# Position rows and type rows of an embedding: from one-hot products and a vector add to two accumulating gathers a tile

## Chip, cores and metric

The kernel runs on one core of a Trainium2 chip. The time is the device time of one execution in microseconds (us), the median of several runs. Inside the core, TensorE (PE), VectorE (DVE), ScalarE (ACT) and GpSimd (POOL) each run an instruction stream of their own and meet only at semaphores; SyncE (SP) issues transfers. An indirect transfer (a gather) is issued by POOL.

## The reference, cut to what matters

16 sequences of 128 tokens, hidden width 192, 12 heads. An embedding with a layer norm, an attention block with a residual, and a mixture of three causal attentions with a residual. Only the first line concerns the change:

```
x = word_emb[input_ids] + type_emb[token_type_ids] + pos_emb[position_ids]
mean, var = mean(x), mean((x - mean)**2)
h = (x - mean) * rsqrt(var + EPS) * gamma + beta
h = h + attn(layernorm(h));  h = h + ffn(layernorm(h))
```

The tables hold 30522 (word), 128 (position) and 2 (type) rows of 192 float32 numbers, 768 bytes each. The type ids are all 1 and the position ids run from 0 to 127 in each sequence, but the kernel reads both from its inputs.

## The kernel before

The 2048 tokens are 16 tiles (T = 16) of 128 tokens, one token a partition. The first phase (embedding, both norms, first attention) is a software pipeline written out by hand: `steps` runs 22 steps s = 0 to 21, and in step s each engine works at up to seven stages, each on another tile. Stage 0 embeds tile s, stage 1 normalises tile s-1 again and makes q, k and v, stage 2 forms the norms of the q and k of tile s-2, stages 3 to 6 are the attention of tiles s-3 to s-6. The order inside a step is fixed for each engine by its own `stages` function, and every engine takes its instructions strictly in that order. The second phase, from about 190 us, is the feed-forward part; it has no embedding in it.

Names that the text uses. `word` holds the gathered rows of all tiles. DVE builds `onehot` (L844: row of position ids compared with the partition number), forms `emb_a` (L849: word row plus type id times the difference of the type rows); PE multiplies `onehot` with the position table, split in three bfloat16 parts (`pos_rows`, L1143), and DVE adds the product (`emb_b`, L855), takes its mean and variance (`st1`, `mv1`) and centres it. For stage 0 POOL then makes `ve1`, `rs1` (`rstd`, L455 and L457), and DVE the embedded row `h0` (L870, printed as h). For stage 1 POOL makes `ve2`, `rs2` on the same two lines. For stage 2 POOL squares q and k (`sq`, L462), DVE sums (`ssq` L888, `ssc`), ACT makes a first guess (`seed`, L589), and POOL refines it in nine small instructions that begin with `nwt_u` (L466) and end with `rnk` (L484). For stage 3 DVE makes `unit` (L896) and POOL `unit_lo` (L494, L495, output qks). `h1t` (L918) is the residual of stage 6, `oa` (L911) the output of stage 5.

POOL's order in a step is: `sq`; `ve2`, `rs2`; nine of `nwt_u` to `rnk`; `vaug`; `ve1`, `rs1`; two of `unit_lo`; in steps 0 and 1 some masks; then the gathers that the table `LATER_WORDS` gives to this step. Eight gathers are issued before step 0, the other eight in steps 0, 1, 3, 4, 5 and 6 (1, 2, 2, 1, 1, 1). Between two of its stages POOL has nothing else.

Of the kernel before, what the change touches and what calls it, by code (L numbers as in the profile page):

```python
# [26 lines left out]
P = 128  # L27
# [6 lines left out]
def block_kernel(nc, word_ids, type_ids, pos_ids, word_emb, pos_emb, type_emb, gamma, beta,  # L34
# [27 lines left out]
    with ctx:  # L62
# [56 lines left out]
        onehot = two("onehot", [P, P], BF16)  # L119
        emb_a = two("emb_a", [P, C])  # L120
        emb_b = two("emb_b", [P, C])
# [47 lines left out]
        s_tabs = sem("tables_loaded")  # L169
# [10 lines left out]
        s_tb = sem("tables_added")  # L180
        s_pp = sem("position_parts")
# [6 lines left out]
        s_word = [sem(f"word_rows_{i}") for i in range(LO + 1)]  # L188
        s_oh = sem("onehot_built")
        s_pos = sem("pos_rows_out")  # L190
# [55 lines left out]
        q0_raw = [pos_row_i[0:HD, 2 * P * i:2 * P * (i + 1)].bitcast(F32) for i in range(2)]  # L246
# [155 lines left out]
        def _(pool):  # L402
            pool.iota(iota_p[:], pattern=[[0, 1]], base=0, channel_multiplier=1,
                      allow_small_or_imprecise_dtypes=True).then_inc(s_pc, 1)
            pool.memset(ident[:], 0.0).then_inc(s_pc, 1)
            pool.wait_ge(s_pc, 2)
# [3 lines left out]
            pool.wait_ge(s_ids, 16)  # L410

            def gather(t):
                pool.indirect_dma_start(  # L413
                    word[:, t, :], None, word_emb,
                    bass.IndirectOffsetOnAxis(ids_w[:, t:t + 1].bitcast(U32), 0)).then_inc(s_word[min(t, LO)], 16)
# [5 lines left out]
            pool.wait_ge(s_pc, 4)  # L421
            pool.affine_select(out=own_pos[:], in_=own_pos[:], compare_op=ALU.is_ge, fill=0.0, base=0,
                               pattern=[[-L, NPOS]], channel_multiplier=1).then_inc(s_pc, 1)
            pool.wait_ge(s_pc, 5)
# [74 lines left out]
            def stages(s, b, on):  # L499
# [9 lines left out]
                if on(0):  # L509
                    wait(pool, s_e1, 4 * s + 4)  # L510
                    rstd(ve1[b], rs1[b], mv1[b], eps[:, 2:3], s_ln1, s)
                if on(3):
                    unit_lo(s - 3, 1 - b)
                if isinstance(s, int) and s < LO:
                    if s == 0:
                        mask_rows(0)
                        causal_mask()
                    if s == 1:
                        mask_rows(1)
                    for t in LATER_WORDS[s]:  # L520
                        gather(t)
                if isinstance(s, int) and s == T + 2:
# [31 lines left out]
        def _(act):  # L554
            act.dma_start(pos_tab[:], pos_emb).then_inc(s_tabs, 16)
            act.dma_start(ids_t[:], type_ids).then_inc(s_tabs, 16)
# [114 lines left out]
            def p_qkcopy(u, b):  # L671
# [12 lines left out]
                act.activation(q0_raw[b], pQ[b][0:HD, 0, 0:2 * P], ACT.Copy).then_inc(q_qe, 1)  # L684
# [76 lines left out]
        def _(dve):  # L761
# [10 lines left out]
            dve.wait_ge(s_pc, 3)  # L772
# [35 lines left out]
            dve.wait_ge(s_tabs, 64)  # L808
            dve.tensor_tensor(type_diff[:], type_tab[:, 1, :], type_tab[:, 0, :], ALU.subtract).then_inc(s_tb, 1)
            dve.tensor_tensor(pos_tab0[:], pos_tab[:], type_tab[:, 0, :], ALU.add).then_inc(s_tb, 1)  # L810
            dve.tensor_copy(type_f[:], ids_t[:]).then_inc(s_tb, 1)
            dve.wait_ge(s_tb, 2)
            dve.tensor_copy(pos_parts[:, 0, :], pos_tab0[:]).then_inc(s_pp, 1)
            dve.wait_ge(s_pp, 1)
            dve.tensor_tensor(pos_rest[:, 0, :], pos_tab0[:], pos_parts[:, 0, :], ALU.subtract).then_inc(s_pp, 1)
            dve.wait_ge(s_pp, 2)
            dve.tensor_copy(pos_parts[:, 1, :], pos_rest[:, 0, :]).then_inc(s_pp, 1)
            dve.wait_ge(s_pp, 3)
            dve.tensor_tensor(pos_parts[:, 2, :], pos_rest[:, 0, :], pos_parts[:, 1, :], ALU.subtract).then_inc(s_pp, 1)

# [21 lines left out]
            def build_onehot(t, b):  # L842
                wait(dve, s_pos, t - 1)
                dve.tensor_scalar(onehot[b][:], pos_row_i[:, bass.ts(t, P)], iota_p[:, 0:1], None, ALU.is_equal).then_inc(s_oh, 1)  # L844

            def embed(t, b):
                if isinstance(t, int) and t < LO:
                    dve.wait_ge(s_word[t], 16)
                dve.scalar_tensor_tensor(emb_a[b][:], type_diff[:], type_f[:, bass.ds(t, 1)],  # L849
# [601 lines left out]
```

## Time and profile before

| | us |
|---|---|
| median of 3 runs (282.56 to 282.61) | 282.59 |
| the profiled execution | 283.24 |
| its span, first to last instruction | 281.50 |
| POOL busy | 132.3 |
| DVE busy | 188.6 |
| PE busy | 241.2 |

The span lies 1.74 us under the time of its own execution; what lies around it is not in the rows. The profiled execution took 0.65 us more than the median.

### The profile page before, as it was taken

The page shows a single profiled execution, that of the slowest core. Times are in us where ns is not written, and L with a number is a line of the kernel's source. Part 1 is how long each engine was busy: PE and PEld are TensorE (multiplying, and loading weights), DVE is VectorE, ACT ScalarE, POOL GpSimd, SP SyncE. Part 2 cuts the span into 40 slices and gives each one's busy share as a digit, 9 for nine tenths or more (in the row PEclk, how much of TensorE's full clock was granted, in tenths as well). Part 3 has the DMA queues.
Part 4 walks back from the last instruction along what each step waited for, and adds up shares of the span by engine and source line. Part 5 has one row for each costly group of instructions (what it writes and reads, how often), then busy time and mean ns, then how long its engine had stood idle before and what let it go on. Part 6 is the DMA issues. An engine that isn't in the chain of part 4 may idle for free.

```text
span 281.5 us, 7145 instructions
## 1 busy us (share of the span) xinstructions
PE 241.2 (86%) x2471; PEld 177.2 (63%) x2471; DVE 188.6 (67%) x538; ACT 164.8 (59%) x461; POOL 132.3 (47%) x332
## 2 busy tenths in 40 slices
PE   4448685999899999999999888799898877999985
PEld 4335464655556656566656555557788866888874
DVE  7653667688888888888875744125657537678772
ACT  1001233577887777787777765303988883665650
POOL 5777687688766678666675435012232210000000
PEclk9857977999999999999999999999999999799999
DMA  6931000000100000000000000000000000001011
GB/s 214 243 71 31 0 12 18 14 17 15 30 16 17 5 13 14 16 16 16 15 5 14 16 16 17 16 14 0 2 1 2 0 1 2 0 30 56 30 58 56
DMA packets 8763, 8.00 MB, mean 28 GB/s; under 512 B 2707, under 2 KB 8151, under 8 KB 8600
## 3 DMA queue, kind: packets, MB, share of 16 engines
q1 hardware_dynamic: 7240, 5.66, 7.0%
q0 software_dynamic: 768, 1.57, 2.1%
q10 hardware_dynamic: 720, 0.31, 0.5%
q8 instruction: 20, 0.33, 0.5%
q14 instruction: 15, 0.12, 0.2%
HBM read 4.40 MB, written 1.57 MB: 21 GB/s over the span
## 4 chain that ended last, share of the span: by engine, by line
PE 40%; POOL 19%; DVE 19%; issue 10%; ACT 7%; DMA 3%; ACTq 1%; POOLq 0%; DVEq 0%
PE psC L1131 4%; PE psA L1235 4%; PE psT L1369 4%; POOL rs L457 3%; DMA lscale<-in_logit_scale 3%; PE psB L1176 3%; DVE h L870 2%; PE psT L1316 2%; DVE ssq L888 2%; PE psD L1226 2%; PE psS L1339 2%; PE psT L1202 2%; DVE oa L911 2%; PE psT L1360 2%; PE psS L1185 2%
## 5 line engine op out<-in xcount | busy, mean ns | idle before, releaser
L903 DVE TENSOR_REDUCE nmx<-psS 128x4 f16<-128x512 f32 x48 | 33.1, 689 | 12.1 <-PE psS L1185 10.4
L617 ACT ACTIVATE et<-psT 128x512 f32<-128x512 f32 x48 | 28.6, 597 | 6.3 <-PE psT L1203 6.1
L607 ACT ACTIVATE qkt<-psB 128x512 f16<-128x512 f16 x48 | 28.3, 590 | 5.5 <-PE psB L1176 5.4
L1161 PE MATMUL psC<-wi_f,xt 128*128 128x384 f32 x64 | 26.9, 546 | 0.0
L457 POOL TENSOR_TENSOR rs<-ve,minus_half 128x1 f32<-128x1 f32 x32 | 19.9, 622 | 2.5
L1213 PE MATMUL psD<-et,vaug 128*32 128x128 f32 x384 | 20.4, 285 | 0.3 <-ACT et L617 0.3
L1131 PE MATMUL psT<-keep_in,ident_h 128*128 128x128 f16 x172 | 16.7, 278 | 3.6 <-DVE ident_b L774 3.6
L1185 PE MATMUL psS<-qkt 64*128 64x128 f16 x192 | 13.8, 223 | 6.6 <-ACT qkt L607 5.2
L1176 PE MATMUL psB<-ident_h,qks 128*128 128x128 f16 x192 | 19.1, 222 | 0.0
L413 POOL DMA_INDIRECT word<-in_word_emb,ids_w x16 | 16.4, 1028 | 5.3 <-issue 3.8
L1202 PE MATMUL psT<-nmt,mm_lhs 64*128 64x128 f16 x192 | 16.8, 221 | 1.7 <-ACT et L617 1.7
L1131 PEld LDWEIGHTS psT<-keep_in,ident_h 128*128 128x128 f16 x172 | 15.6, 130 | 3.9 <-issue 3.7
L870 DVE SCALAR_TENSOR_TENSOR h<-nrg,rs,beta_b 128x192 f32<-128x192 f32 x16 | 10.6, 664 | 10.7 <-POOL rs L457 10.5
L1131 PE MATMUL psC<-keep_in,ident_h 128*128 128x128 f16 (+1 forms) x151 | 16.7, 261 | 0.0
L1185 PEld LDWEIGHTS psS<-qkt 64*128 64x128 f16 x192 | 5.5, 94 | 17.6 <-ACT qkt L607 14.2
L1203 PE MATMUL psT<-qkt 48*128 48x128 f16 x192 | 16.4, 217 | 0.0
L1161 PEld LDWEIGHTS psC<-wi_f,xt 128*128 128x128 f32 x64 | 11.9, 207 | 6.9 <-ACT xt L571 1.9
L533 POOL TENSOR_TENSOR p_rw<-p_rl,wg_b 128x192 f32<-128x192 f32 x8 | 4.8, 599 | 24.1 <-ACT p_rl L700 24.1
L466 POOL TENSOR_TENSOR nwt_u<-ssc,seed 128x24 f32<-128x24 f32 x16 | 3.8, 235 | 24.9 <-ACT seed L589 24.9
L602 ACT ACTIVATE qks<-unit 128x384 f16<-128x384 f32 x32 | 15.1, 530 | 0.0
L1143 PE MATMUL psA<-pos_parts,onehot 128*128 128x192 bf16 x48 | 7.1, 260 | 9.3 <-DVE onehot L844 8.7
L1202 PEld LDWEIGHTS psT<-nmt,mm_lhs 64*128 64x128 f16 x192 | 8.5, 94 | 10.2 <-issue 9.7
(222 smaller groups left out, 692.9 us busy)
## 6 DMA issues: line engine op xcount, KB each, us to landing
hb<-h1t SPq DMA_DIRECT2D x16, 96.0 KB
out<-qkf SPq DMA_DIRECT2D x8, 192.0 KB, 2.0
pos_row_i<-in_pos_ids SPq DMA_DIRECT2D x1, 1024.0 KB
wi_f<-in_w_in SPq DMA_DIRECT2D x1, 288.0 KB
word<-in_word_emb,ids_w POOLq DMA_INDIRECT x16, 3.2
type_tab<-in_type_emb SPq DMA_DIRECT2D x1, 192.0 KB
w_f<-in_w_qk SPq DMA_DIRECT2D x1, 192.0 KB
wi_f<-in_w_in SPq DMA_DIRECT2D x1, 144.0 KB
```

The source lines that it names most:

```text
L413: pool.indirect_dma_start(word[:, t, :], None, word_emb, bass.IndirectOffsetOnAxis(ids_w[:, t:t + 1].bitcast(U32), 0)).then_inc(s_word[min ...
L457: pool.tensor_tensor(rs[:], ve[:], minus_half[:, 0:1], ALU.pow).then_inc(s_own, 1)
L607: act.activation(qkt[b][:, g, :, :].rearrange("p a n -> p (a n)"), trb, ACT.Copy).then_inc(s_qkt, 1)
L617: act.activation(et[b][:, 2 * g:2 * g + 2, :, :].rearrange("q j p c -> q p j c"), psT[:, :, 0:2 * P].rearrange("q p (j c) -> q p j c", j=2 ...
L903: dve.tensor_reduce(dst, psS[:, :, 0:2 * P].rearrange("q p (j c) -> q p j c", j=2), AX.X, ALU.max, negate=True).then_inc(s_mx, 1)
L1131: pe.matmul(bank[:, 0:width], ident_h[:], keep_in[:, 0:width], start=True, stop=True)
L1161: m = pe.matmul(psC[:, 0:2 * C], xt[b][:, c, :], wi_f[:, c, 0:2 * C], start=(c == 0), stop=(c == 1))
L1176: m = pe.transpose(trb[:, i * P:(i + 1) * P], qks[b][:, h0_:h0_ + 2, :].rearrange("p h x -> p (h x)"), ident_h[:])
L1185: m = pe.matmul(psS[:, p, j * P:(j + 1) * P], qkt[b][r, g, j, :], qkt[b][r, g, 2 + j, :], start=True, stop=True)
L1202: pe.matmul(o, mm_lhs[r, 2 * g + j, :], nmt[b][r, :], start=True, stop=False)
L1203: m = pe.matmul(o, qkt[b][rs, g, 2 + j, :], qkt[b][rs, g, j, :], start=False, stop=True)
L1213: m = pe.matmul(pvt[SLOT * i:SLOT * (i + 1), g * P:(g + 1) * P], vaug[b][:, HG * g + i, :], et[b][:, 2 * g + j, p, :], start=True, stop=True)
```

## The change

The one-hot, the table broadcast over partitions, the products and DVE's two additions are gone, and so are the transfers that fed them (the position ids broadcast to all partitions, both type rows, the position table). For each tile POOL now issues three gathers into the same 768 bytes of each partition: the word rows, then the position rows and then the type rows, the last two with an addition done in the transfer (`compute_op=ALU.add`). Each of these two waits on POOL until the one before it for that tile has landed. DVE takes its statistics straight from `word`, once the type rows of the tile have landed.

```diff
         def _(sp):
             sp.dma_start(ids_w[:], word_ids).then_inc(s_ids, 16)
-            sp.dma_start(pos_row_i[:], pos_ids.partition_broadcast(P)).then_inc(s_tabs, 16)
-            sp.dma_start(type_tab[:].rearrange("p a c -> p (a c)"),
-                         type_emb.rearrange("a c -> (a c)").partition_broadcast(P)).then_inc(s_tabs, 16)
+            sp.dma_start(ids_p[:], pos_ids).then_inc(s_idx, 16)
+            sp.dma_start(ids_t[:], type_ids).then_inc(s_idx, 16)
...
+            def add_rows(table, ids, t, behind, done):
+                pool.wait_ge(behind, 16)
+                pool.indirect_dma_start(word[:, t, :], None, table,
+                                        bass.IndirectOffsetOnAxis(ids[:, t:t + 1].bitcast(U32), 0),
+                                        compute_op=ALU.add).then_inc(done, 16)
+
+            def add_pos(t):
+                add_rows(pos_emb, ids_p, t, s_word[t], s_ps[t])
+
+            def add_type(t):
+                add_rows(type_emb, ids_t, t, s_ps[t], s_pt[t])
...
-            for t in range(2):
+            for t in range(3):
                 gather(t)
+            pool.wait_ge(s_idx, 32)
+            add_pos(0)
...
-            for t in range(2, 8):
+            add_type(0)
+            for t in range(3, 6):
                 gather(t)
-            LATER_WORDS = ((8,), (9, 10), (), (11, 12), (13,), (14,), (15,), ())
+            add_pos(1)
+            add_pos(2)
+            add_type(1)
+            LATER_WORDS = ((6, 7), (8, 9), (10, 11), (12, 13), (14, 15))
...
                     for t in LATER_WORDS[s]:
                         gather(t)
+                if s + 3 < T:
+                    add_pos(s + 3)
+                if s + 2 < T:
+                    add_type(s + 2)
...
             def embed_stats(t, b):
-                wait(dve, s_e1, 4 * t + 2)
-                dve.bn_stats(st1[b][:], emb_b[b][:]).then_inc(s_e1, 1)
-                wait(dve, s_e1, 4 * t + 3)
+                dve.wait_ge(s_pt[t], 16)
+                dve.bn_stats(st1[b][:], word[:, t, :]).then_inc(s_e1, 1)
+                wait(dve, s_e1, 2 * t + 1)
                 dve.bn_aggr(mv1[b][:], st1[b][:]).then_inc(s_e1, 1)
...
             def stages(s, b, on):
-                if on(0):
-                    build_onehot(s, b)
-                    embed(s, b)
...
-                if on(0):
-                    embed_rows(s, b)
...
-                if on(0):
-                    pos_rows(s, b)
```

Smaller edits go with it: the iota for the one-hot goes, the second phase's `q0_raw` gets memory of its own instead of borrowing that of the position ids, and the setup of the split position table (seven DVE instructions, L809 to L819) goes.

Where the instructions stand on POOL. The first place is ahead of step 0 (from the first gather to the first `rstd`). Before (L413 is a word gather):

```order
L413 DMA word<-in_word_emb,ids_w 128x192 [waits ids_loaded]
L413 DMA word<-in_word_emb,ids_w 128x192
L420 MEMSET own_pos 128x8
L422 AFFINE_SELECT own_pos<-own_pos 128x8 [waits pool_constants]
L425 AFFINE_SELECT own_pos<-own_pos 128x8 [waits pool_constants]
L413 DMA word<-in_word_emb,ids_w 128x192 x6
L455 TENSOR_TENSOR ve<-mv,eps 128x1 [waits embed_dve,weights_zeroed]
```

And now (L395 is a word gather, L402 an accumulating one):

```order
L395 DMA word<-in_word_emb,ids_w 128x192 x2
L402 DMA word<-in_pos_emb,ids_p 128x192 [waits word_rows_0,other_ids_loaded]
L418 MEMSET own_pos 128x8
L420 AFFINE_SELECT own_pos<-own_pos 128x8 [waits pool_constants]
L423 AFFINE_SELECT own_pos<-own_pos 128x8 [waits pool_constants]
L402 DMA word<-in_type_emb,ids_t 128x192 [waits position_rows_0]
L395 DMA word<-in_word_emb,ids_w 128x192 x3
L402 DMA word<-in_pos_emb,ids_p 128x192 [waits word_rows_1]
L402 DMA word<-in_pos_emb,ids_p 128x192 [waits word_rows_2]
L402 DMA word<-in_type_emb,ids_t 128x192 [waits position_rows_1]
L458 TENSOR_TENSOR ve<-mv,eps 128x1 [waits embed_dve,weights_zeroed]
```

Eight gathers stood here and eleven stand here now, and three of them have a landing to wait for with everything behind them.

The second place is POOL at the end of step 3 and the start of step 4, with `unit_lo` (two rows), the transfers, and `sq` behind them. Now:

```order
L497 TENSOR_TENSOR qks<-unit,qks 128x12x16 [waits unit_hi]
L498 TENSOR_TENSOR qks<-unit,qks 128x12x16
L395 DMA word<-in_word_emb,ids_w 128x192 x2
L402 DMA word<-in_pos_emb,ids_p 128x192 [waits word_rows_6]
L402 DMA word<-in_type_emb,ids_t 128x192 [waits position_rows_5]
L465 TENSOR_TENSOR sq<-qkf 128x384 [waits square_sums,qk_copied]
```

Before:

```order
L494 TENSOR_TENSOR qks<-unit,qks 128x12x16 [waits unit_hi]
L495 TENSOR_TENSOR qks<-unit,qks 128x12x16
L413 DMA word<-in_word_emb,ids_w 128x192 x2
L462 TENSOR_TENSOR sq<-qkf 128x384 [waits square_sums,qk_copied]
```

Two transfers have become four between the same neighbours. Counted over the steps, the transfers on POOL are now 4 in each of steps 0 to 4, 2 in each of steps 5 to 12, and 1 in step 13 (with the 11 ahead of step 0, 48 in all); before they were 1, 2, 0, 2, 1, 1, 1 in steps 0 to 6 and none later (with 8 ahead, 16).

## Rows read from the trace of the kernel before

**Rows 1.** The page: busy time of each engine over the span.

```profile
PE 241.2 (86%) x2471; PEld 177.2 (63%) x2471; DVE 188.6 (67%) x538; ACT 164.8 (59%) x461; POOL 132.3 (47%) x332
```

**Rows 2.** Stretches: length, busy of PE, PEld, DVE, ACT, POOL; clock; DMA.

```profile
14.20:28.10 13.90, 9.01 (x58) 7.01 (x58) 6.38 (x23) 1.73 (x5) 10.93 (x22) 0.61 0.23 50
81.30:139.60 58.30, 56.09 (x667) 35.18 (x669) 49.20 (x134) 45.28 (x106) 40.47 (x119) 1.00 0.05 14
```

**Rows 3.** Chain that ended last, a step without gathers: start, us, what.

```profile
119.22 0.37 DVE oa L911
...
121.50 0.36 DVE h1t L918
121.86 0.47 DVE ssq L888
...
122.96 0.24 POOL nwt_u L466
```

**Rows 4.** Timeline of POOL, same step: start, us, instruction, idle before it.

```profile
114.62 0.23 POOL L466 TENSOR_TENSOR nwt_u<-ssc,seed 128x24 f32<-128x24 f32 x1 [1.90 <-ACT seed L589]
...
118.80 0.66 POOL L495 TENSOR_TENSOR qks<-unit,qks 128x192 f16<-128x192 f32 x1
...
119.42 0.82 POOL L462 TENSOR_TENSOR sq<-qkf 128x384 f32<-128x384 f32 x1
```

**Rows 5.** Timeline of POOL, a step with one gather (step 6).

```profile
63.93 0.23 POOL L466 TENSOR_TENSOR nwt_u<-ssc,seed 128x24 f32<-128x24 f32 x1 [0.93 <-ACT seed L589]
...
68.79 1.08 POOL L413 DMA_INDIRECT word<-in_word_emb,ids_w  x1 [0.17 <-issue]
69.90 0.84 POOL L462 TENSOR_TENSOR sq<-qkf 128x384 f32<-128x384 f32 x1
...
72.80 0.23 POOL L466 TENSOR_TENSOR nwt_u<-ssc,seed 128x24 f32<-128x24 f32 x1 [0.93 <-ACT seed L589]
```

**Rows 6.** Timeline of POOL, steps 2 to 4.

```profile
26.00 0.84 POOL L462 TENSOR_TENSOR sq<-qkf 128x384 f32<-128x384 f32 x1
...
28.09 0.24 POOL L466 TENSOR_TENSOR nwt_u<-ssc,seed 128x24 f32<-128x24 f32 x1 [0.46 <-ACT seed L589]
...
30.81 0.55 POOL L457 TENSOR_TENSOR rs<-ve,minus_half 128x1 f32<-128x1 f32 x1
...
39.98 1.09 POOL L413 DMA_INDIRECT word<-in_word_emb,ids_w  x1 [0.17 <-issue]
...
42.38 0.84 POOL L462 TENSOR_TENSOR sq<-qkf 128x384 f32<-128x384 f32 x1
...
54.81 0.24 POOL L466 TENSOR_TENSOR nwt_u<-ssc,seed 128x24 f32<-128x24 f32 x1 [1.50 <-ACT seed L589]
```

**Rows 7.** Timeline of DVE, the step with one gather.

```profile
69.98 0.98 DVE L849 SCALAR_TENSOR_TENSOR emb_a<-type_diff,type_f,word 128x192 f32<-128x192 f32 x1
```

**Rows 8.** The tile word: ns least, median, most; us to landing.

```profile
L413 POOL DMA_INDIRECT word<-in_word_emb,ids_w x16: 942/1014/1263, 3.1 to 68.8; - x16
L849 DVE SCALAR_TENSOR_TENSOR emb_a<-type_diff,type_f,word x16: 404/406/983, 12.1 to 136.9; 128x192 f32<-128x192 f32 x16
...
DMA to landing us min/median/max: 2.6/3.2/8.2
```

**Rows 9.** Transfers in the first 20 us: total; the gathers' median landing.

```profile
DMA packets 3955, 3.67 MB, mean 184 GB/s; under 512 B 2273, under 2 KB 3493, under 8 KB 3826
...
word<-in_word_emb,ids_w POOLq DMA_INDIRECT x9, 6.5
```

**Rows 10.** Timeline of POOL, the start.

```profile
14.18 0.35 POOL L455 TENSOR_TENSOR ve<-mv,eps 128x1 f32<-128x1 f32 x1 [0.30 <-DVE mv L861]
...
17.73 1.01 POOL L413 DMA_INDIRECT word<-in_word_emb,ids_w  x1 [0.17 <-issue]
18.78 0.20 POOL L455 TENSOR_TENSOR ve<-mv,eps 128x1 f32<-128x1 f32 x1
...
23.71 1.01 POOL L413 DMA_INDIRECT word<-in_word_emb,ids_w  x1 [0.40 <-issue]
```

More of the change, by code:

```diff
@@ L187, in block_kernel @@
         s_w2l = sem("w2_low")
-        s_word = [sem(f"word_rows_{i}") for i in range(LO + 1)]
-        s_oh = sem("onehot_built")
-        s_pos = sem("pos_rows_out")
+        s_idx = sem("other_ids_loaded")
+        s_word = [sem(f"word_rows_{i}") for i in range(T)]
+        s_ps = [sem(f"position_rows_{i}") for i in range(T)]
+        s_pt = [sem(f"type_rows_{i}") for i in range(T)]
         s_e1 = sem("embed_dve")
@@ L244, in block_kernel @@
         k_bd = sb("k_bd", [P, U, 3, 2 * P])
-        q0_raw = [pos_row_i[0:HD, 2 * P * i:2 * P * (i + 1)].bitcast(F32) for i in range(2)]
+        q0_raw = two("q0_raw", [HD, 2 * P])
         v_all = word[:].rearrange("p t c -> p (t c)").rearrange("p (k d) -> p k d", d=HD)
@@ L412, in gather, with rows_of @@
[L412 to L415, printed above, removed]
-            for t in range(2):
+            def rows_of(dst, table, ids, t, done):
+                pool.indirect_dma_start(dst, None, table, bass.IndirectOffsetOnAxis(ids[:, t:t + 1].bitcast(U32), 0)).then_inc(done, 16)
+            def gather(t):
+                rows_of(word[:, t, :], word_emb, ids_w, t, s_word[t])
@@ L509, in stages @@
                 if on(0):
-                    wait(pool, s_e1, 4 * s + 4)
+                    wait(pool, s_e1, 2 * s + 2)
                     rstd(ve1[b], rs1[b], mv1[b], eps[:, 2:3], s_ln1, s)
@@ L683, in p_qkcopy @@
                 wait(act, q_cv, 2 * (u - 1))
[L684 removed]
+                act.activation(q0_raw[b][:], pQ[b][0:HD, 0, 0:2 * P], ACT.Copy).then_inc(q_qe, 1)
                 act.activation(q[0:HD, :], pQ[b][0:HD, 0, 0:2 * P], ACT.Identity, bias=conv_c[:, 3:4], scale=conv_c[:, 1:2]).then_inc(q_qe, 1)
@@ L840, in w2_setup @@
                 dve.tensor_tensor(w2_lo[:], w2_f[:], w2_hi[:].bitcast(F32), ALU.subtract).then_inc(s_w2l, 1)
[L842 to L849, printed above, removed]
-                                         word[:, bass.ds(t, 1), :].rearrange("p a c -> p (a c)"), ALU.mult, ALU.add).then_inc(s_e1, 1)
-            def embed_rows(t, b):
-                wait(dve, s_e1, 4 * t + 1)
-                wait(dve, s_pos, t + 1)
-                dve.tensor_tensor(emb_b[b][:], emb_a[b][:], psA[:, 0:C], ALU.add).then_inc(s_e1, 1)
             def embed_stats(t, b):
-                wait(dve, s_e1, 4 * t + 2)
-                dve.bn_stats(st1[b][:], emb_b[b][:]).then_inc(s_e1, 1)
-                wait(dve, s_e1, 4 * t + 3)
+                dve.wait_ge(s_pt[t], 16)
+                dve.bn_stats(st1[b][:], word[:, t, :]).then_inc(s_e1, 1)
+                wait(dve, s_e1, 2 * t + 1)
                 dve.bn_aggr(mv1[b][:], st1[b][:]).then_inc(s_e1, 1)
             def centre(t, b):
-                wait(dve, s_e1, 4 * t + 4)
-                dve.scalar_tensor_tensor(nrg[b][:], emb_b[b][:], mv1[b][:, 0:1], gamma_b[:], ALU.subtract, ALU.mult).then_inc(s_aff, 1)
+                wait(dve, s_e1, 2 * t + 2)
+                dve.scalar_tensor_tensor(nrg[b][:], word[:, t, :], mv1[b][:, 0:1], gamma_b[:], ALU.subtract, ALU.mult).then_inc(s_aff, 1)
             def normalise(t, b):
@@ L959, in stages @@
                         w2_setup()
-            steps(dve, stages, T, LAST, lambda: dve.wait_ge(s_word[LO], 16 * (T - LO)))
+            steps(dve, stages, T, LAST)
             def p_stats(u, b):
@@ L1131, in keep_warm @@
                     pe.matmul(bank[:, 0:width], ident_h[:], keep_in[:, 0:width], start=True, stop=True)
-            pe.wait_ge(s_pc, 3)
+            pe.wait_ge(s_pc, 2)
             pe.wait_ge(s_id, 3)
             keep_warm(psT[:, 0, :], 60)
-            pe.wait_ge(s_pp, 4)
-            def pos_rows(t, b):
-                wait(pe, s_oh, t + 1)
-                wait(pe, s_h1, t - 5)
-                wait(pe, s_v, t - 1)
-                for k in range(3):
-                    m = pe.matmul(psA[:, 0:C], onehot[b][:], pos_parts[:, k, :], start=(k == 0), stop=(k == 2))
-                m.then_inc(s_pos, 1)
             def x_transpose(t, b):
                 wait(pe, s_xn, t + 1)
-                wait(pe, s_e1, 4 * (t + 1) + 2 if not isinstance(t, int) else 4 * min(t + 1, T - 1) + 2)
+                wait(pe, s_v, t)
                 wait(pe, s_h1, t - 4)
```

47 lines of the change are left out of this document (9 added, 38 removed).

## The prediction

> **What bounds the kernel now.** I read the page first. PE is busy for 86% of the span, DVE 67%, POOL 47% [rows 1]: by that alone POOL has room for 32 more transfers of about 1 us. But the change adds to POOL only in the first 130 us, so I read that stretch by its own rows. In seven steps without gathers, 81.3 to 139.6 us, POOL is busy for 40.5 of 58.3 us, and PE for 56.1, 8.0 a step [rows 2]. The chain of work that ended last goes round once a step, 8.33 us, and passes through several engines: `oa` on DVE, transposes and projection on PE, `h1t`, then `ssq` on DVE, `seed` on ACT, and from `nwt_u` on through POOL back to DVE [rows 3]. So POOL is not full, but it is on the loop: its `nwt_u` waits 1.90 us for `seed` [rows 4], and `seed` hangs on `sq`, POOL's own first instruction of the step, by way of `ssq`. Whatever POOL does between `unit_lo` and `sq` has only the room between the end of `sq` (120.24) and the start of `ssq` (121.86) to hide in [rows 3, 4]. That is 1.6 us, and exactly there the change puts its transfers.
>
> **What one transfer costs.** A word gather holds POOL for 1.01 us in the median, 0.94 to 1.26 [rows 8]. As a block, from the first transfer's start to the next instruction, one takes 1.11 us (68.79 to 69.90) [rows 5] and two take 2.40 (39.98 to 42.38) [rows 6], so each further one 1.3, and four 5.0 (2.40 + 2 x 1.3).
>
> An accumulating gather is not in the trace. Bounds: not below 0.94, since it still makes 128 descriptors of one row for the same tile. At most twice the 1.01, if reading the destination costs as much again. I take the word gather's 1.3 a piece: same form, rows and bytes, and nothing in the rows prices the destination's read. Both ends stay in the range.
>
> The Trainium skill ("DMA: Bandwidth & Descriptors", Anatomy of one DMA — SWDGE (gpsimd) path) puts the sequencer's dispatch of a POOL transfer at about 50 ns and calls descriptor generation small; its fit, 2.0 us plus bytes over 436e3, estimates 2.2 us to landing for our 98,304 bytes. The trace disagrees with both, 1.01 us of POOL and a landing of 2.6 at least; by the page's figures the 32 transfers would hold POOL for a few us in all and the time would not rise, which is the third rival below.
>
> **Start, up to step 0 on POOL.** Removed: 1.31 MB of transfers (1024 + 192 + 96 KB) of 3.67 MB in the first 20 us [rows 9], PE's and DVE's table work. Added: waits for landings in POOL's own stream. Gathers there land after 6.5 us in the median [rows 9], in the quiet part after 3.2, never under 2.6 [rows 8]. With a third of the bytes gone I take 5.0. Then: word rows of tile 0 issued at 3.1 [rows 8], landed 8.1; position rows issued 8.1, landed 13.1; type rows issued 13.1. Behind that stand three word gathers (14.4, 15.7, 17.0) and two position gathers (18.3, 19.6); the type rows of tile 1 wait until the position rows of 18.3 have landed, 3.2 later, 21.5, and end at 22.6. Only then comes the first `ve1`. Before it came at 14.18 [rows 10]: **+8.4**. DVE is covered (type rows of tile 0 are there at 18.1, statistics take about a microsecond). With landings of 2.6 the same walk gives 19.3 (+5.1), with 6.5 it gives 25.6 (+11.4).
>
> **Steps 0 to 4, four transfers each.** Here the chain goes through POOL almost all the time, so I lay the old durations end to end and put blocks of 5.0 in.
> - Step 0: first `ve1` to first transfer 3.55 (14.18 to 17.73) [rows 10], block 5.0: next `ve2` at 31.2 (before 18.78).
> - Step 1: `ve2` to first transfer 4.93 (18.78 to 23.71) [rows 10], block 5.0: `sq` at 41.1 (before 26.00) [rows 6].
> - Step 2: `sq` to the end of `rs1` 5.36 (26.00 to 31.36) [rows 6], 0.17 idle ahead of a transfer, block 5.0: `sq` at 51.6. From `sq` to `nwt_u`, through DVE and ACT, 2.09 (26.00 to 28.09) [rows 6]: 53.7.
> - Steps 3 and 4: `nwt_u` to first transfer 4.86 (63.93 to 68.79) [rows 5], block 5.0, 2.09: 11.95 each, so 65.7 and 77.6. Before, this `nwt_u` came at 54.81 [rows 6]: **+22.8** in all, of it 14.4 in these five steps.
>
> **Steps 5 to 12, two transfers each.** `nwt_u` to the transfer is 4.86 in the gather step, and 5.0 in the later steps (114.62 to the end of L495 at 119.46, and 0.17) [rows 4, 5]; I take 5.0. Then 2.40 and 2.09: **9.5 a step**. The same stretch took 54.81 to 122.96 before, 68.15 us [rows 3, 6]; eight steps of 9.5 take 76.0: **+7.9**. PE's 8.0 a step then fits in 9.5.
>
> What DVE loses (a stretch here: with a transfer beside it `emb_a` took 0.98 against a median of 0.41 [rows 7, 8]; that cost is gone with `emb_a`) and what PE loses (three matmuls a step) buys nothing where POOL sets the pace. The cover of these savings is gone only in steps 13 to 15, with one or no transfer. Step 13 would need 5.0 + 1.11 + 2.09 = 8.2 on POOL, and PE's 8.0 is the floor; I put 8.1 against 8.33 for each of the three, **-0.6**. Steps 16 to 21 and the second phase do not change; the shift stays.
>
> **Sum.** 8.4 + 14.4 + 7.9 - 0.6 = +30.1. Against the profiled execution's own 283.24 this is 313.3; against the median, 0.65 lower, **312.7 us**. The measurement tells about 0.2% (0.6 us) from no change.
>
> **Rivals.**
> 1. *The accumulating gather costs POOL more than the plain one.* For it: it must read a second source; against it: nothing measured. Each 0.1 us adds 3.2 over 32 transfers, nearly all in the path. With 1.5 in place of 1.01: +16, 328; with twice the cost: +32, 345. If landings are slower too, the two serial waits at the start add up to 3. I give it 25%, mostly at its lower end.
> 2. *POOL's slack takes more than I allow.* The step with one gather took 8.87 (63.93 to 72.80) [rows 5], only 0.54 over 8.33, though its block is 1.1 long. If each added transfer cost 0.54 and not up to 1.3, and the start 5.1: 32 x 0.54 + 5.1 = 22, 305; with slack used twice as well in steps 3 and 4, 297. Against: the 1.6 us of room is there once a step and the first transfer has taken most of it. 12%.
> 3. *The other side: an indirect transfer's span on POOL is only queueing, and later work flows past it.* Place: between `unit_lo` and `sq`. Then DVE's and PE's relief decides: steps 5 to 15 at 8.1, so 9.12 falls to about 8.3 and the later ones gain 0.23 each (together 4), and the start shrinks by 0.6 as three landings of 3.2 after 3.1 are ready ahead of 14.18: 278. It decides if a transfer holds POOL for under 0.5 us. Against: `sq` followed the gather's end within 0.1 us in both rows [rows 5, 6]. 3%.
> 4. *PE's clock.* From 14.2 to 28.1 us, PE busy 9.0 of 13.9, the granted clock was 0.61 (a mix of 1.2 and 2.4 GHz), and 1.00 in the dense stretch [rows 2]. With steps of 12 us the ramp is looser. If some steps after step 4 ran at 1.2 GHz, 8.0 us of PE would pass 9.5: each such step up to +4, two of them 320. 5%.
>
> The forecast itself, POOL as the pace with a transfer of about 1.0 us, has 54%; its own range is 306 to 321 (the start's two ends, and 9.35 to 9.8 a step). No change within 0.2% has 1%. Range for 8 in 10: **304 to 333**, to the lower half of rival 1 above, and part of rival 2 below. Faster 0.03 (rival 3), same 0.01, slower 0.96.
>
> **What would show it.** In the profile after: POOL busy up by about 32 (132 to 164); `ve1` of tile 0 at about 22.6; blocks of four transfers of 5.0 in steps 0 to 4; `nwt_u` to `nwt_u` 9.5 in steps 5 to 12 with next to no idle ahead of `nwt_u` beyond the 0.4 to 0.6 of ssq and seed that `ve2`, `rs2` do not fill; the chain of these steps running through POOL's transfers and `sq`, DVE's share smaller; about 8.1 in steps 13 to 15; the second phase as long as now. Wrong would be: an accumulating gather clearly over 1.1 us (rival 1), steps near 8.5 (rival 2), or `sq` starting before the transfer's end (rival 3).

## The result and the profile after

The changed kernel takes 333.99 us (median of 4 runs, 333.47 to 334.89) against 282.57 for the kernel before beside it: ratio 1.182, 95% interval 1.180 to 1.185. That is 51 us slower, where 30 were forecast, and 1.0 us above the top of the stated range. The profiled execution took 333.79, with a span of 332.1. The ratios are taken over fast executions, those within 1.5% of the fastest of the same kernel; this leaves out one single execution, of experiment 12.

The page after, to be held against [rows 1]:

```profile
span 332.1 us, 6991 instructions
PE 246.1 (74%) x2423; PEld 178.2 (54%) x2423; DVE 171.7 (52%) x483; ACT 164.1 (49%) x461; POOL 182.7 (55%) x363
POOL 40%; PE 28%; issue 10%; DVE 9%; ACT 8%; DMA 4%; POOLq 0%; DVEq 0%; ACTq 0%
```

POOL is busy for 50 us more (132.3 to 182.7), DVE for 17 less, and the first entry of the chain that ended last is POOL with 40%. POOL's busy share has still only risen to 55%: the page's average hides that POOL has nothing to do in the second phase.

The tile `word` after, to be held against [rows 8] (ns least, median, most; first and last start; then us to landing):

```profile
L395 POOL DMA_INDIRECT word<-in_word_emb,ids_w x16: 942/986/1433, 4.8 to 81.1; - x16
L402 POOL DMA_INDIRECT word<-in_pos_emb,ids_p x16: 1552/1621/1661, 10.6 to 167.5; - x16
L402 POOL DMA_INDIRECT word<-in_type_emb,ids_t x16: 1542/1566/1848, 14.5 to 178.2; - x16
...
DMA to landing us min/median/max: 2.6/3.5/5.0
```

A word gather costs POOL what it did, 0.99 us. An accumulating one, that is one that adds to what lies in its destination, costs **1.6**, not the 1.0 that I had taken.

One of the steps 5 to 12 on POOL's timeline (start, us, instruction, idle before it), against [rows 4, 5]:

```profile
109.27 0.23 POOL L469 TENSOR_TENSOR nwt_u<-ssc,seed 128x24 f32<-128x24 f32 x1 [0.46 <-ACT seed L595]
...
114.48 1.65 POOL L402 DMA_INDIRECT word<-in_pos_emb,ids_p  x1 [0.18 <-issue]
116.43 1.56 POOL L402 DMA_INDIRECT word<-in_type_emb,ids_t  x1 [0.30 <-issue]
117.43 1.44 POOL L465 TENSOR_TENSOR sq<-qkf 128x384 f32<-128x384 f32 x1
...
120.12 0.23 POOL L469 TENSOR_TENSOR nwt_u<-ssc,seed 128x24 f32<-128x24 f32 x1 [0.46 <-ACT seed L595]
```

`sq` is shown to start at 117.43, while the transfer ahead of it ends at 117.99, but it also lasts 1.44 instead of 0.83, and so ends 0.88 after the transfer: I read this as an instruction that is taken early and waits until the transfer lets go. From the start of the last accumulating transfer to where `sq` would have started at its usual length, it is 1.61 us; from one accumulating transfer to the next 1.95 here, and 1.85 to 1.95 elsewhere. `nwt_u`, which waited 1.90 us for `seed` before, waits 0.46.

The chain of one such step shows the new loop: POOL, one sum on DVE, one guess on ACT, POOL again (start, us, what). Nothing of PE is left in it, against [rows 3], and DVE's `ssq`, which had stood behind `h1t`, now waits 1.33 us for POOL's `sq`:

```profile
93.13 1.65 POOL word L402
94.78 0.30 issue
95.08 1.56 POOL word L402
96.64 0.88 POOL sq L465
97.54 0.56 DVE ssq L866
98.13 0.23 DVE ssc L869
98.38 0.32 ACT seed L595
98.77 0.24 POOL nwt_u L469
```

The start on POOL, against [rows 10]:

```profile
4.83 1.21 POOL L395 DMA_INDIRECT word<-in_word_emb,ids_w  x1 [3.28 <-DMA ids_w<-in_word_ids]
...
10.62 1.59 POOL L402 DMA_INDIRECT word<-in_pos_emb,ids_p  x1 [2.07 <-DMA word<-in_word_emb,ids_w]
...
14.52 1.58 POOL L402 DMA_INDIRECT word<-in_type_emb,ids_t  x1 [1.67 <-DMA word<-in_pos_emb,ids_p]
...
24.96 0.77 POOL L458 TENSOR_TENSOR ve<-mv,eps 128x1 f32<-128x1 f32 x1
```

The word ids arrive 1.7 us later than before, POOL stands for 2.07 and 1.67 us until transfers have landed (their data is in place and the semaphore is raised), and the first `ve1` comes some 11 us late: the transfer ahead of it ends at 25.5, and it is done at 25.7.

Where the 50.6 us between the two profiled executions arise, by the starts of `nwt_u` and the first `ve1` (of step 5, 54.81 before and 88.00 now, and so on):

| stretch | before | after | more | forecast |
|---|---|---|---|---|
| up to the first `ve1` (now the end of the transfer ahead of it) | 14.2 | 25.5 | 11.3 | 8.4 |
| from there to `nwt_u` of step 5 (54.81; 88.00) | 40.6 | 62.5 | 21.9 | 14.4 |
| steps 5 to 12 (to 122.96; 173.16) | 68.15 | 85.16 | 17.0 | 7.9 |
| steps 13 to 15 (to 147.96; 198.90) | 25.0 | 25.7 | 0.7 | -0.6 |
| the rest | 133.5 | 133.2 | -0.3 | 0 |

### The profile page after: what moved, and what is told of

Same layout as the page of the kernel before. It is cut to its first block, busy times and chain, and to the rows that moved or that the text cites. A ratio compares the mean times of both kernels' runs of the same rounds, so it can differ in the third digit from the quotient of the medians.

```text
span 332.1 us, 6991 instructions
## 1 busy us (share of the span) xinstructions
PE 246.1 (74%) x2423; PEld 178.2 (54%) x2423; DVE 171.7 (52%) x483; ACT 164.1 (49%) x461; POOL 182.7 (55%) x363
## 3 DMA queue, kind: packets, MB, share of 16 engines
HBM read 6.21 MB, written 1.57 MB: 23 GB/s over the span
## 4 chain that ended last, share of the span: by engine, by line
POOL 40%; PE 28%; issue 10%; DVE 9%; ACT 8%; DMA 4%; POOLq 0%; DVEq 0%; ACTq 0%
POOL word L402 14%; POOL word L395 4%; PE psC L1103 3%; PE psT L1330 3%; POOL sq L465 3%; PE psT L1277 3%; POOL rs L460 2%; DVE ssq L866 2%; PE psS L1300 2%; POOL qks L498 2%; PE psA L1198 2%; POOL qks L497 2%; DMA word<-in_word_emb,ids_w 2%; PE psB L1139 1%; PE psT L1321 1%
## 5 line engine op out<-in xcount | busy, mean ns | idle before, releaser
L1114 PE MATMUL psA<-ident,xn 128*128 128x128 f32 x32 | 8.1, 344 | 38.9 <-DVE xn L861 38.9
L1124 PE MATMUL psC<-wi_f,xt 128*128 128x384 f32 x64 | 33.4, 657 | 0.0
L402 POOL DMA_INDIRECT word<-in_pos_emb,ids_p x16 | 25.9, 1617 | 5.6 <-issue 3.5
L866 DVE TENSOR_REDUCE ssq<-sq 128x24 f32<-128x384 f32 x16 | 8.8, 550 | 38.8 <-POOL sq L465 38.8
L402 POOL DMA_INDIRECT word<-in_type_emb,ids_t x16 | 25.4, 1586 | 6.1 <-issue 4.1
L1114 PEld LDWEIGHTS psA<-ident,xn 128*128 128x128 f32 x32 | 4.0, 174 | 39.4 <-DVE xn L861 39.4
L595 ACT ACTIVATE seed<-ssc,seed_bias 128x24 f32<-128x24 int32 x16 | 5.0, 314 | 36.9 <-DVE ssc L869 36.6
L395 POOL DMA_INDIRECT word<-in_word_emb,ids_w x16 | 17.0, 1060 | 7.4 <-issue 4.2
L465 POOL TENSOR_TENSOR sq<-qkf 128x384 f32<-128x384 f32 x16 | 21.0, 1312 | 0.1
L460 POOL TENSOR_TENSOR rs<-ve,minus_half 128x1 f32<-128x1 f32 x32 | 18.2, 569 | 2.5
L1124 PEld LDWEIGHTS psC<-wi_f,xt 128*128 128x128 f32 x64 | 14.5, 251 | 8.9 <-issue 5.3
```

Source lines behind the costliest of these rows:

```text
L395: pool.indirect_dma_start(dst, None, table, bass.IndirectOffsetOnAxis(ids[:, t:t + 1].bitcast(U32), 0)).then_inc(done, 16)
L402: pool.indirect_dma_start(word[:, t, :], None, table, bass.IndirectOffsetOnAxis(ids[:, t:t + 1].bitcast(U32), 0), compute_op=ALU.add).then ...
L460: pool.tensor_tensor(rs[:], ve[:], minus_half[:, 0:1], ALU.pow).then_inc(s_own, 1)
L465: pool.tensor_tensor(sq[b][:], qkf[b][:], qkf[b][:], ALU.mult).then_inc(s_sq, 1)
L1124: m = pe.matmul(psC[:, 0:2 * C], xt[b][:, c, :], wi_f[:, c, 0:2 * C], start=(c == 0), stop=(c == 1))
```

## The experiments

Each was run beside the kernel before on the same chip, but not all on one chip: 1 to 8 on one, 9 to 11 on a second, 12 on a third. The median of the kernel before moved between 281.7 and 282.6 over these sets and that of the result, so kernels of different sets are compared by their ratios. The kernels of 1 to 6 and 12 leave out parts of the sum, so they measure a price and are no replacement.

**1. The addition alone.** Position and type rows are gathered plainly over the word rows; waits, tables and places stay.

```diff
-                                        bass.IndirectOffsetOnAxis(ids[:, t:t + 1].bitcast(U32), 0),
-                                        compute_op=ALU.add).then_inc(done, 16)
+                                        bass.IndirectOffsetOnAxis(ids[:, t:t + 1].bitcast(U32), 0)).then_inc(done, 16)
```

> The changed kernel with the addition taken out of the 32 transfers: position and type rows are gathered plainly over the word rows, at the same places of POOL's stream, with the same waits, tables and ids (so the embedding is wrong by the missing sums). Theory: the miss of the prediction is the price of the addition on POOL, 1.6 us a transfer in the trace of the changed kernel against 1.0 for a word gather. Then these 32 take about 1.0 us each, blocks of four fall from about 6.2 to 5.0, steps 5 to 12 from 10.65 to about 9.4, and the time falls by 17 to 21, to 313 to 317. Rival A: the 1.6 comes from the small tables (all partitions read the same type row, or near position rows) or from the wait ahead of the transfer: then it stays at 1.6 and the time at 332 to 335. Rival B: PE's lower clock in the loose ramp and the late ids cost the missing time: then the transfers get shorter but the time stays above 320.

313.21 us, ratio 1.111 (1.108 to 1.114). The tile `word`:

```profile
L402 POOL DMA_INDIRECT word<-in_pos_emb,ids_p x16: 944/1014/1075, 10.8 to 149.3; - x16
L402 POOL DMA_INDIRECT word<-in_type_emb,ids_t x16: 942/946/1076, 13.7 to 158.6; - x16
```

The same tables and waits, and 1.0 us: the 0.6 is the addition's, and rival A (tables, waits) is out. The difference of the ratios, 1.182 - 1.111, is 20 us of 282; 32 times 0.6 is 19. Rival B is out as a main cause. This kernel also tests the rest of my walk, which had priced just this one. Its `nwt_u` of steps 3, 4 and 5 stand at 53.34, 65.58 and 78.85; forecast were 53.7, 65.7 and 77.6. Its steps 5 to 11 take 9.37 in the mean (78.85 to 144.44, seven of them); forecast were 9.5. That its first `ve1` also stands where it was forecast, 22.84 against 22.6, is partly luck: the word ids came 2.0 us later than I had them (5.13 against 3.1) and the first landing took 5.65 us at most and not 5.0, but the position rows landed within 2.95 (10.78 to 13.73), where I had put 5.0 again.

**2. What PE, DVE and the setup give back.** The 32 transfers and their waits are left out, statistics wait for the word rows alone.

```diff
-            add_pos(0)
...
-            add_type(0)
...
-            add_pos(1)
-            add_pos(2)
-            add_type(1)
...
-                if s + 3 < T:
-                    add_pos(s + 3)
-                if s + 2 < T:
-                    add_type(s + 2)
...
-                dve.wait_ge(s_pt[t], 16)
+                dve.wait_ge(s_word[t], 16)
```

> The changed kernel without its 32 added transfers and their waits; statistics start from the word rows alone (position and type rows are left out of the sum). This shows all that PE, DVE and the setup transfers give back when POOL gets nothing in exchange. Theory: little, since the freed instructions lie beside the loop: steps 8 to 15 at 8.2 instead of 8.33, 1 to 2 us less in steps 5 to 7, the first ve1 near 12.6 instead of 14.2, against 2 to 4 us more in steps 0, 2 and 4, which now hold two gathers each instead of 1, 0 and 1: 280 to 285. Rival: the relief of PE and DVE is large and was only buried: under 278.

281.56 us, ratio 0.998 (0.996 to 1.000). With nothing given in exchange the change wins 0.2%, and by the interval no more than 0.4%. Its steps 9 to 15 take 8.19 (98.35 to 106.54 for one), as expected, against 8.33; ten word gathers in steps 0 to 4 eat what that and the start bring.

**3, 4 and 6. What the addition's price depends on.** The 32 transfers over half of the partitions, over half of the columns, and (6) plain ones over half of the partitions; in each the other half of the rows or columns is left out. The question is whether the price goes by descriptors (the orders to move one row each, 128 for a full transfer) or by bytes.

```diff
-                pool.indirect_dma_start(word[:, t, :], None, table,
-                                        bass.IndirectOffsetOnAxis(ids[:, t:t + 1].bitcast(U32), 0),
+                pool.indirect_dma_start(word[0:64, t, :], None, table,
+                                        bass.IndirectOffsetOnAxis(ids[0:64, t:t + 1].bitcast(U32), 0),
```

The edit of 4 (other rows and half sums, so that the descriptors stay as many), and then that of 6:

```diff
-                pool.indirect_dma_start(word[:, t, :], None, table,
+                pool.indirect_dma_start(word[:, t, 0:96], None, table.rearrange("v (a c) -> (v a) c", a=2),
```

```diff
-                pool.indirect_dma_start(word[:, t, :], None, table,
-                                        bass.IndirectOffsetOnAxis(ids[:, t:t + 1].bitcast(U32), 0),
-                                        compute_op=ALU.add).then_inc(done, 16)
+                pool.indirect_dma_start(word[0:64, t, :], None, table,
+                                        bass.IndirectOffsetOnAxis(ids[0:64, t:t + 1].bitcast(U32), 0)).then_inc(done, 16)
```

> The changed kernel with the 32 accumulating transfers over partitions 0 to 63 only (the other half of the tokens gets no position and type rows). Half as many descriptors, half the bytes. Theory: POOL's time is spent per descriptor: a transfer falls from 1.6 to about 0.9 to 1.2 us and the time by 13 to 22, to 312 to 321. Rival: a fixed cost of an accumulating transfer, whatever its size: it stays near 1.6 and 334.

> The changed kernel with the 32 accumulating transfers over 96 of the 192 columns, from tables viewed as twice as many half rows (so other rows, and half of each row's sum left out). As many descriptors, half the bytes. Theory, POOL pays per descriptor: 1.6 us as before and the time within 2 us of 334. Rival, POOL's time goes with the bytes that the addition reads: near 1.2 to 1.3 us, time 322 to 326.

> Plain gathers in place of the accumulating ones, over partitions 0 to 63 only (half of the rows left out, nothing added). With the half-size accumulating transfer at 1.44 to 1.49 us against 1.57 to 1.62 at full size, POOL pays about 1.3 fixed and 1 ns or 2 a row. If the addition's 0.6 is a fixed price, this plain half-size gather takes about 0.82 us against 0.95, the same 0.13 less. If the addition costs per row, the plain one moves by less than 0.05.

Times, of a single execution each: 329.65, 332.25 and 310.43 us. The transfers' rows, of 3, then 4, then 6:

```profile
L402 POOL DMA_INDIRECT word<-in_type_emb,ids_t x16: 1414/1438/1741, 14.3 to 174.0; - x16
```

```profile
L402 POOL DMA_INDIRECT word<-in_type_emb,ids_t x16: 1542/1566/1676, 14.5 to 178.3; - x16
```

```profile
L402 POOL DMA_INDIRECT word<-in_type_emb,ids_t x16: 892/904/1019, 13.4 to 156.7; - x16
```

My theory of a price per descriptor missed: half the rows take 1.44 of 1.57 us, not 0.9 to 1.2. Bytes do not matter to POOL (1.566 us at both lengths of a row). Plain: 0.90 at 64 rows, 0.95 at 128. So the addition costs 0.53 at 64 rows and 0.62 at 128, which makes about 0.45 fixed and 0.17 for 128 rows (by the line through two sizes, an estimate). My expectation for 6 knew only the two pure cases: a plain transfer that moves by 0.13 for a fixed price, by under 0.05 for one per row. It moved by 0.04, the sign for a price per row; but most of the addition's price is there at half the rows too, so it is a mixture. What POOL does in the fixed part no row shows.

**5. One accumulating transfer a step.** Type transfers left out, DVE waits for the position rows.

```diff
-            add_type(0)
...
-            add_type(1)
...
-                if s + 2 < T:
-                    add_type(s + 2)
...
-                dve.wait_ge(s_pt[t], 16)
+                dve.wait_ge(s_ps[t], 16)
```

> The changed kernel with the 16 position transfers alone; the 16 accumulating type transfers are left out (the sum lacks the type row). This asks what a single accumulating transfer a step costs, against none (281.6) and two (334). Theory: the room between the end of sq and ssq takes the first one in part. Steps 5 to 12: 5.0 + 1.6 + 2.1 = 8.7, 0.5 over the 8.2 without any and 2.0 under the 10.65 with two; steps 0 to 4 fall from about 6.2 of transfers to 4.3; in sum 298 to 304, clearly under the middle of 308. Rival, every transfer costs the same: 308.

302.75 us, ratio 1.074 (1.069 to 1.079). Against nothing (281.6) the first transfer costs 21 us, and the second 31 more: the first is partly covered. Of the 21, 17 have arisen when `nwt_u` of step 5 starts (73.26 against 56.17). In steps 10 to 12 (117.84, 126.49, 135.13) a step is 8.65 with one, 10.5 with two and 8.19 with none: +0.5, then +1.9.

**7 and 8. The start.** In 7 two word gathers fill the wait between the position and type rows of tile 0, and transfers which that tile does not need go behind the first `rs1`; the table of the later word gathers changes with it, and its last three stand in steps 4, 5 and 6. In 8 the position and type ids go to ScalarE's queue, ahead of gamma and beta.

```diff
             add_pos(0)
...
-            add_type(0)
-            for t in range(3, 6):
-                gather(t)
-            add_pos(1)
-            add_pos(2)
-            add_type(1)
+            gather(3)
+            gather(4)
+            add_type(0)
+            add_pos(1)
...
-            LATER_WORDS = ((6, 7), (8, 9), (10, 11), (12, 13), (14, 15))
+            LATER_WORDS = ((5, 6), (7, 8), (9, 10), (11, 12), (13,), (14,), (15,))
...
+                if s == 0:
+                    add_pos(2)
...
+                if s == 0:
+                    add_type(1)
```

And of 8:

```diff
-            sp.dma_start(ids_p[:], pos_ids).then_inc(s_idx, 16)
-            sp.dma_start(ids_t[:], type_ids).then_inc(s_idx, 16)
...
+            act.dma_start(ids_p[:], pos_ids).then_inc(s_idx, 16)
+            act.dma_start(ids_t[:], type_ids).then_inc(s_idx, 16)
             act.dma_start(gamma_b[:], gamma.partition_broadcast(P)).then_inc(s_misc, 16)
```

> The changed kernel with the same 48 transfers, ordered so that POOL does not stand waiting at the start: two word gathers between the position and the type rows of tile 0, and the transfers that tile 0 does not need put behind the first rs1. Theory: the start's loss is partly POOL idle (2.07 and 1.67 us ahead of the first position and type transfer), the rest POOL work that is only moved. Then the time falls by 1 to 3 us, to 331 to 333. Rival: the first ve1 sets the start, it comes 7 us earlier, and the time falls by 5 or more, under 329.

> The changed kernel with the position and type ids loaded from ScalarE's queue ahead of gamma and beta, not from SP's. In the changed kernel the word ids land at 4.8 us, before at 3.1, though issued at the same moment. If the two broadcasts gamma and beta, which now go first on ScalarE's queue, hold them up, the first gather starts near 3.1 again. If it is the two id loads right behind them on SP's queue, it also goes back to 3.1; if it stays at 4.6 to 5.1, neither order is the cause. Time 332 to 334.

Experiment 7: 334.28 us, ratio 1.184 (1.180 to 1.189), no gain. The first `ve1` comes 4 to 5 us earlier:

```profile
20.99 0.35 POOL L456 TENSOR_TENSOR ve<-mv,eps 128x1 f32<-128x1 f32 x1 [2.11 <-DVE mv L841]
```

but `nwt_u` of step 2 stands at 47.27 against 47.98: the moved transfers are paid again in step 0. At step 5 it is 1.9 us ahead (86.06 against 88.00), with one word gather less in step 4; steps 5 and 6, with one more each, take 12.2 and 12.3 and not 10.8 and 10.5, and the lead is gone. POOL has the same 48 transfers to do, only elsewhere. The small gain that I had expected did not come, and the large one of the rival neither. Experiment 8: the word ids land at once again, at 2.90 instead of 4.83:

```profile
2.90 1.46 POOL L393 DMA_INDIRECT word<-in_word_emb,ids_w  x1 [1.36 <-DMA ids_w<-in_word_ids]
```

and the time is 334.24 (one execution), again no gain. Which of the two orders did it, this run cannot tell, since it moved both. Its lead of 1.2 us at step 2 (46.82 against 47.98) is still 0.9 at step 13 (172.26 against 173.16), and then step 13 takes 10.39 us and not 9.37, at a lower granted clock of PE (rival 4 below). So the first `ve1` alone is a poor measure of the start, and what an earlier start is worth stays open.

**9 and 10. The place of a transfer.** The kernel before, one-hot products and all, with its eight later word gathers one in each of steps 5 to 12; in 9 between `rs2` and `nwt_u`, in 10 between `unit_lo` and `sq` as before. The edit of 9:

```diff
-            LATER_WORDS = ((8,), (9, 10), (), (11, 12), (13,), (14,), (15,), ())
+            LATER_WORDS = {s: (s + 3,) for s in range(5, 13)}
...
+                for t in LATER_WORDS.get(s, ()):
+                    gather(t)
                 if on(2):
                     rnorm(s - 2, b)
...
-                    for t in LATER_WORDS[s]:
-                        gather(t)
```

10 has the same table, with the loop left where the last two lines are taken out here. Both give each gather a semaphore of its own.

> The kernel before, one-hot products and all, with its eight later word gathers moved: one in each of steps 5 to 12 (in place of 1, 2, 0, 2, 1, 1, 1 in steps 0 to 6), and on POOL between rs2 and nwt_u, where POOL waits 1.9 us for seed. Theory (the place of a transfer in the loop decides its price, not POOL's busy share): a block of 1.3 us disappears in the wait of 1.9, steps 5 to 12 take 8.33 as without gathers, which gives 1.5 in steps 5 to 7, and steps 0, 1, 3 and 4 lose transfers of 1.1, 2.3, 2.4 and 1.1, of which other chains give back half at most: 275 to 279, faster than before. Rival (a transfer costs POOL about the same wherever it stands): 281 to 283.

> The same kernel with the same one gather in each of steps 5 to 12, but at the old place, between unit_lo and sq. It differs from the other kernel by the place alone. Theory: each costs the 0.5 of the step with one gather, eight times: 3 to 5 us slower than the other one, so 278 to 283. Rival: no difference between the two places (within 0.5 us).

Experiment 9: 277.6 us, ratio **0.982** (0.979 to 0.985), faster than both kernels. Experiment 10: 281.75, ratio 0.998 (0.996 to 1.000). POOL in 9, one step:

```profile
89.75 0.82 POOL L462 TENSOR_TENSOR sq<-qkf 128x384 f32<-128x384 f32 x1
...
91.57 1.07 POOL L413 DMA_INDIRECT word<-in_word_emb,ids_w  x1 [0.18 <-issue]
93.31 0.22 POOL L466 TENSOR_TENSOR nwt_u<-ssc,seed 128x24 f32<-128x24 f32 x1 [0.67 <-ACT seed L589]
```

and in 10:

```profile
87.73 0.23 POOL L466 TENSOR_TENSOR nwt_u<-ssc,seed 128x24 f32<-128x24 f32 x1 [0.93 <-ACT seed L589]
...
92.89 1.08 POOL L413 DMA_INDIRECT word<-in_word_emb,ids_w  x1 [0.17 <-issue]
94.00 0.84 POOL L462 TENSOR_TENSOR sq<-qkf 128x384 f32<-128x384 f32 x1
...
96.89 0.23 POOL L466 TENSOR_TENSOR nwt_u<-ssc,seed 128x24 f32<-128x24 f32 x1 [0.93 <-ACT seed L589]
```

The same transfer, 1.1 us of POOL. In 9 it disappears in the wait for `seed` (idle left 0.67), and a step takes 8.37 (84.94 to 93.31) against 8.33 without a gather; in 10 it pushes `sq`, and a step takes 8.86 to 9.17. From `nwt_u` of step 5 to that of step 13 it is 67.7 us (50.70 to 118.42) against 72.0 (51.68 to 123.67). The kernel before took 68.2 there and reached step 5 at 54.81: both experiments win 3 to 4 us in steps 0 to 4, which lose six gathers, and 10 pays it back in steps 5 to 12, while 9 does not.

**11. The same place in the changed kernel.** From step 2 on the type transfer stands between `rs2` and `nwt_u`.

```diff
+                if 2 <= s and s + 2 < T:
+                    add_type(s + 2)
                 if on(2):
                     rnorm(s - 2, b)
...
-                if s + 2 < T:
+                if s < 2:
                     add_type(s + 2)
```

> The changed kernel with the type transfer of each step from 2 on moved to the same place, between rs2 and nwt_u; the position transfer stays. Here POOL waits only 0.46 us at that place. Theory (POOL is full in this kernel, so only its idle time can be won): steps 5 to 12 go from 10.6 to about 10.0 to 10.2, the time falls by 3 to 6, to 328 to 331. Rival (the place between unit_lo and sq is what costs, as in the kernel before): steps fall by the whole transfer to 8.7 and the time to 318 or less.

330.56 us, ratio 1.171 (1.168 to 1.175). The time is as expected; steps 5 to 12 take 10.46 in the mean (87.14 to 170.83) against 10.65 (10.0 to 10.2 were expected). POOL's wait of 0.46 us ahead of `nwt_u` is gone, and a step wins 0.2 us; steps 2 to 4 win 1.6 us together, and step 13 0.5. In this kernel POOL is full, and the place no longer decides.

**12. The bound for any cheaper addition.** The kernel of 2 (position and type rows left out) with its word gathers placed as in 9: eight ahead of step 0, one in each of steps 5 to 12.

> The changed kernel without its 32 added transfers (position and type rows left out), and with the word gathers where the faster kernel has them: eight ahead of step 0, one in each of steps 5 to 12, between rs2 and nwt_u. Against that kernel (277.6 us) it shows what the one-hot products, DVE's additions and their setup transfers cost once gathers are out of the way, and so how much any cheaper way of adding these rows could win. Theory: steps 5 to 15 at 8.2 and not 8.33, 1.5 us in all, and about 1 us at the start: 274.5 to 277. Rival: the relief was hidden behind the gathers before and is worth 5 us or more: under 273.

277.07 us (274.71 to 278.94), ratio 0.978 (0.974 to 0.981). Against 0.982 for 9, the intervals overlap: one-hot products, DVE's additions and their transfers cost 1 us or so in 282, if anything (the time is at the upper edge of what was expected). The profiled executions show no gain in the stretch at all: `nwt_u` of step 16 starts at 143.61 here and at 143.40 in 9. The steps from 10 on are shorter (8.2 against 8.3 to 8.4), but the first `ve1` comes 0.65 us later (14.75 against 14.10).

## Why the prediction was wrong, point by point

- **The bound and the place: right.** POOL was the pace in steps 0 to 12, and the second phase did not move. Experiments 9 and 10 show that the place decides a transfer's price while POOL has idle time, 11 that it no longer does once POOL is full.
- **The plain gather, 1.3 a piece: right** (1.25 to 1.3 from one to the next in experiment 1).
- **"I take the word gather's 1.3 a piece: same form, rows and bytes": this step failed.** It is 1.95 from one accumulating transfer to the next and 1.61 in the last place, 0.6 more each. The bound I had written, at most twice the 1.01, holds. Experiment 1 puts the step at 20 us of the 21 that I missed; without the addition the changed kernel takes 313.21 us, close to the 312.7 that I had forecast. My expectation in experiment 3 for why (per descriptor) failed as well; the price is mostly fixed.
- **The start, +8.4: too small by 2.9.** The word ids came 1.7 later, which I had not foreseen; the landing of the first word rows took at most 5.8 us (4.83 to 10.62) against 5.0, but that of the position rows at most 3.9 (10.62 to 14.52) against 5.0; and the four accumulating transfers from 14.52 on took 1.5 us more than I had for them and their wait. Experiments 7 and 8 brought the first `ve1` forward by 4 us and by about 1, and neither time fell.
- **Steps 0 to 4, +14.4 against 21.9.** Ten accumulating transfers at 0.6 are 6 of the 7.5. The rest is mostly a wait of 1.10 us for ScalarE's `unit_hi` (output qks) in step 4, which before was 0.81 and which I had left out of that step. In experiment 1 this step is 1.3 us too long (13.27 against 11.95) for the same reason. The wait after, and before:

```profile
78.06 0.55 POOL L497 TENSOR_TENSOR qks<-unit,qks 128x192 f16<-128x192 f32 x1 [1.10 <-ACT qks L608]
```

```profile
49.11 0.55 POOL L494 TENSOR_TENSOR qks<-unit,qks 128x192 f16<-128x192 f32 x1 [0.81 <-ACT qks L602]
```

- **Steps 5 to 12, 9.5 a step against 10.65.** Two at 0.6 explain it (9.5 + 1.2 = 10.7). That DVE's and PE's relief buys nothing here, experiments 1 and 2 bear out.
- **Steps 13 to 15, 8.1 each.** 9.37, 8.18 and 8.19. Step 13 has an accumulating transfer where 1.11 had been put in, which is 0.5 of its miss; most of the rest goes with PE's clock (rival 4 below). By the prediction's own figures three steps of 8.1 against 8.33 are -0.7 and not -0.6, which changes nothing.
- **Rivals.** Rival 1 is what happened. I priced it at +16 with 1.5 us a transfer, close to what came, but gave it 25% and let the range end in its lower half. Rival 2 holds for the first transfer of a step only (+0.5, then +1.9, experiment 5). Rival 3 is out: a transfer held POOL for 1.0 or 1.6 us, and everything behind it waited. Its sign did appear, `sq` is shown as started 0.56 us ahead of the transfer's end, but it ended 0.88 behind it, so the sign was badly chosen. The Trainium skill ("DMA: Bandwidth & Descriptors", Anatomy of one DMA — SWDGE (gpsimd) path) calls the time of descriptor generation small. These measurements disagree, with 1.0 and 1.6 us of POOL for 128 rows, if that is what POOL's time goes on. Rival 4 is there in steps 5 to 12, and small:

```profile
98.77:109.27 10.50, 7.91 (x92) 4.86 (x92) 6.25 (x17) 7.42 (x17) 8.90 (x20) 0.99 0.18 29
109.27:120.12 10.85, 10.36 (x92) 6.32 (x92) 6.12 (x17) 6.46 (x16) 8.98 (x19) 0.69 0.20 22
```

These are two stretches of the kernel after, columns as in [rows 2]. With a granted clock of 0.69, a mix of 1.2 and 2.4 GHz, PE is busy for 10.4 us instead of 7.9, and the step takes 0.35 more. Over steps 5 to 12 this adds at most 1.2 us (85.16 - 8 x 10.50), and not all of that is the clock's: the step from 120.12 to 130.79 took 10.67 at 1.00. In step 13, where POOL has one accumulating transfer and is no longer full, the clock weighs more. The same step, with the same transfers but half the columns, in experiment 4, then in the kernel after, then in experiment 8:

```profile
173.47:182.09 8.62, 7.83 (x92) 4.84 (x92) 6.95 (x17) 6.37 (x16) 7.33 (x18) 1.00 0.16 20
173.16:182.53 9.37, 8.84 (x88) 5.45 (x91) 7.27 (x17) 6.50 (x16) 7.68 (x19) 0.82 0.10 15
172.26:182.65 10.39, 9.88 (x84) 5.98 (x84) 6.45 (x17) 6.49 (x16) 7.74 (x19) 0.70 0.09 14
```

At a granted clock of 1.00 it takes 8.62 us, at 0.82 it takes 9.37, at 0.70 it takes 10.39. Experiment 7, with full columns, also shows 8.65 at 1.00. So the clock is worth about 0.7 us in the kernel after, and took experiment 8's lead. These are single executions.

## What to carry to other kernels

Read the price of moving work onto an engine from the loop, not from its busy share: find the wait in which the instruction could disappear and how long it is, and look for another wait of the same engine first (moving eight gathers won 1.8%, while removing 48 matmuls and all that fed them brought 0.2% by experiment 2 and 0.4%, within the noise, by 12 against 9). An operation with a new mode (here an addition in the transfer) has a price of its own: measure it alone before 32 of them go into a full loop, and if it cannot be measured, take the middle of its bounds and not the price of the nearest row, which lies at their lower end. Before work is taken off an engine, leave it out once without replacement: that bound was 0.2% here. And compare kernels at the end of the stretch, not at its first instruction: two leads at the start were gone by step 14.

## What the runs showed of the hardware

- An accumulating indirect transfer of 128 rows holds POOL for 1.57 to 1.62 us in the median, a plain one for 0.95 to 1.01; the addition's 0.6 is about 0.45 fixed and 0.17 for the rows (an estimate from the type transfers of 64 and 128 rows), whatever their length (1.566 us at 384 and at 768 bytes a row).
- What is issued behind and beside a small first transfer moves its landing: the word ids, 8 KB, first on SyncE's queue in every kernel here, let POOL start its first gather at 3.1 to 3.3 (before, and experiments 9 and 10), at 4.0 to 5.1 (the changed kernel and its variants with the same order, 3.97 in experiment 7 and 5.13 in 1), or at 2.90 (experiment 8, one execution).
- An instruction behind an accumulating transfer is shown as started about 0.55 us before the transfer ends, and lasts longer by about as much (1.44 for 0.83).
- In step 13 the granted clock of PE goes with the length of the step: 8.62 us at 1.00, 9.37 at 0.82, 10.39 at 0.70 (experiment 4, after, experiment 8).
